# Sandwich layer on 8 cores: another order in the key prefix, and 49 matmuls of a zeroed tile

### Which function is being tuned?

```python
x = x + layernorm(attn(layernorm(x)))
x = x + layernorm(ffn(layernorm(x)))
...
# attn, x: (4, 2048, 2048), 8 heads, chunks of 128 tokens
q = x @ Wq;  k = x @ Wk * scaling
gk = log_sigmoid(x @ Wkg1 @ Wkg2 + bkg2) / 16
v = x @ Wv;  g = x @ Wg + bg
# per head: S_t = exp(gk_t) * S_{t-1} + k_t^T v_t;  o_t = q_t S_t
o = silu(g) * layernorm(o);  return o @ Wo
...
# ffn: Hadamard transform, 8-bit activations, ternary weights, all 8192 wide
return h_bitlinear(silu(h_bitlinear(x, w_gate)) * h_bitlinear(x, w_up), w_down)
```

### What was edited?

TensorE's list: 28 matmuls of a zeroed tile (`warm_t`, written once by VectorE, in the memory of a buffer that is used later) stand ahead of the first transposes, 5 behind them, 12 ahead of the first key product, and 4 behind the transposes of chunk 1. They write a PSUM bank that the next product there overwrites, and nobody reads them. The first key product, the second half of chunk 0's second gate product and chunk 0's suffix sums now stand ahead of chunk 1's transposes. The key weights' loads 2 and 3 are issued ahead of the load of chunk 1. On ScalarE, a cast of key weights or an absolute sum now stands between `gate_ln` and `decay`, where it stood behind `decay` and `x_rstd`. The second half of chunk 6's key product goes into bank 0, so that the last three products use banks 1, 0 and 1.

```diff
+    warm_t = AT("warm_t", [128, 640], BF16, O_M)
...
+    def kp_bank(n, half):
+        return 0 if (n, half) == (6, 1) else half
...
-            if n >= 1:
-                t.wait_ge(s_kpe[half], n)
+            if (n, half) == (6, 1):
+                t.wait_ge(s_kpe[0], 8)
+            elif n >= 1:
+                t.wait_ge(s_kpe[half], n - (n == 7 and half))
             for j in range(16):
-                mm = t.matmul(out=ps[half][:, 0:512], lhsT=xT[:, j, c * 128:(c + 1) * 128],
+                mm = t.matmul(out=ps[kp_bank(n, half)][:, 0:512], lhsT=xT[:, j, c * 128:(c + 1) * 128],
...
+        def keep_busy(n):
+            for _ in range(n):
+                t.matmul(out=ps[1][:, 0:512], lhsT=warm_t[:, 0:128], rhs=warm_t[:, 128:640],
+                         start=True, stop=True)
+
+        t.wait_ge(s_set, 1)
+        keep_busy(28)
+        t.wait_ge(s_kc, 1)
         x_transposes(0)
+        keep_busy(5)
         t.wait_ge(s_kc, 2)
         gate1(0)
-        t.wait_ge(s_set, 1)
         t.wait_ge(s_kc, 5)
         gate2(0, 0)
-        x_transposes(1)
-        gate1(1)
         gate2(0, 1)
         suffix(0, 0)
         suffix(0, 1)
+        keep_busy(12)
+        k_prefix(0, 0)
+        x_transposes(1)
+        keep_busy(4)
+        gate1(1)
         for n in range(8):
             if n:
                 x_transposes(n + 2)
             if n < 7:
                 gate2(n + 1, 0)
-            k_prefix(n, 0)
+            if n:
+                k_prefix(n, 0)
...
-        t.wait_ge(s_kpe[0], 8)
+        t.wait_ge(s_kpe[1], 7)
...
         # VectorE
         t1_copy(0)
+        cast_wk(v.tensor_copy, v, 2)
         x_stats(1)
         x_norm(1)
-        cast_wk(v.tensor_copy, v, 2)
-        t1_copy(1)
-        x_stats(2)
         for n in range(8):
             if n == 0:
+                k_decay(0, 0)
+                x_stats(2)
+                t1_copy(1)
                 x_norm(2)
-                k_decay(0, 0)
...
         # ScalarE
         cast_wk(cast, s, 1)
-        x_rstd(1)
         gate_ln(0, 0)
-        x_transposed(1)
         gate_ln(0, 1)
         cast_wk(cast, s, 3)
-        x_rstd(2)
         decay(0, 0)
         decay(0, 1)
+        x_rstd(1)
+        x_transposed(1)
+        x_rstd(2)
         for n in range(8):
...
             if n == 0:
                 x_transposed(2)
+                x_rstd(3)
+            elif n < 3:
+                cast_wk(cast, s, 3 + 2 * n)
+            else:
+                sum_some(1)
             if n < 7:
                 decay(n + 1, 0)
                 decay(n + 1, 1)
-            if n == 0:
-                x_rstd(3)
             x_rstd(n + 4)
-            if 1 <= n < 3:
-                cast_wk(cast, s, 3 + 2 * n)
-            elif n >= 3:
-                sum_some(1)
...
         # DMA queue of SyncE
-        load_wk(0)
-        load_wk(1)
+        for i in range(4):
+            load_wk(i)
         load_x(1)
-        load_wk(2)
-        load_wk(3)
```

More of the change, by code:

```diff
@@ L760, in tensor_program @@
     def tensor_program(t):
-        t.wait_ge(s_kc, 1)
         def x_transposes(n):
@@ L1216, in vector_program @@
             v.memset(tile[:], 1.0)
+        v.memset(warm_t[:], 0.0)
         for i, val in enumerate(CVALS):
@@ L1250, in k_decay @@
             v.wait_ge(s_dec, w + 1)
-            v.tensor_tensor(out=kp[:, c, half * 512:(half + 1) * 512], in0=ps[half][:, 0:512],
+            v.tensor_tensor(out=kp[:, c, half * 512:(half + 1) * 512], in0=ps[kp_bank(n, half)][:, 0:512],
                             in1=dec_of(n, half)[:], op=OP.mult).then_inc(s_kpe[half], 1)
```

### What does the profiler show before the change?

One profiled execution on the slowest core, in us unless ns is written; L12 is line 12 of the kernel. 1 busy time (PEld: TensorE's weight loads), 2 busy tenths in 40 slices (PEclk: granted clock), 3 DMA queues, 4 the chain that ended last, 5 costly groups with the idle time before them and its releaser, 6 DMA issues.

```text
span 2208.6 us, 30482 instructions; the slowest of 8 cores (2198.6 to 2208.6 us)
## 1 busy us (share of the span) xinstructions
PE 2081.0 (94%) x10264; PEld 972.6 (44%) x10264; DVE 1294.9 (59%) x1838; ACT 1202.8 (54%) x1308; POOL 91.3 (4%) x156
## 2 busy tenths in 40 slices
PE   4889999999889988999999999999998999999998
PEld 2444445555434443444444444444443444444443
DVE  4656053555635857554444668779977898584002
ACT  3643674443535577887776455554755676763000
POOL 1000000000000001000000000000001011110000
PEclk9999999999999999999999999999999999999999
DMA  8779699979967278899888889888967698884223
GB/s 283 229 216 284 195 237 261 228 203 198 222 152 208 79 247 287 300 341 334 305 302 296 293 309 326 305 312 280 329 221 248 226 326 281 281 300 134 77 77 115
DMA packets 95781, 543.69 MB, mean 246 GB/s; under 512 B 11341, under 2 KB 11597, under 8 KB 41358
## 3 DMA queue, kind: packets, MB, share of 16 engines
q1 hardware_dynamic: 62574, 441.23, 59.2%
q0 software_dynamic: 14768, 67.22, 13.4%
q10 hardware_dynamic: 18288, 33.30, 5.0%
HBM read 533.41 MB, written 41.94 MB: 261 GB/s over the span
## 4 chain that ended last, share of the span: by engine, by line
PE 78%; DVE 8%; issue 5%; DMA 5%; ACT 4%; DVEq 0%; ACTq 0%; SPq 0%; POOLq 0%
PE ps L1161 34%; PE ps L1169 19%; PE ps L925 4%; PE ps L946 4%; PE ps L1030 3%; PE ps L891 3%; PE ps L866 2%; PE ps L816 2%; PE ps L903 2%; PE ps L1090 1%; DMA wfb<-wut 1%; DMA wq_s<-wq 1%; PE ps L1103 1%; DMA xin<-x_pre 1%; ACT xT L1846 1%
## 5 line engine op out<-in xcount | busy, mean ns | idle before, releaser
L1161 PE MATMUL ps<-xq,tq 128*128 128x512 bf16 x4096 | 898.5, 381 | 2.0 <-DVE tq L1509 1.9
L1161 PEld LDWEIGHTS ps<-xq,tq 128*128 128x128 fp8e4 x4096 | 401.2, 98 | 490.3 <-issue 14.5
L2022 ACT ACTIVATE wfb<-wfb,is_col 128x2048 int8<-128x2048 f32 x192 | 382.8, 1997 | 131.0 <-DMA wfb<-wut 97.3
L1169 PE MATMUL ps<-tq,P 128*128 128x512 fp8e4 x1920 | 423.4, 381 | 3.9 <-DMA tq<-tern_d 3.7
L1823 ACT ACTIVATE wfb<-wfb 128x2048 f32<-128x2048 f32 x173 | 329.4, 1905 | 136.7 <-DMA wfb<-wdt 57.7
L1169 PEld LDWEIGHTS ps<-tq,P 128*128 128x128 bf16 x1920 | 188.0, 98 | 233.4 <-issue 9.4
L1509 DVE TENSOR_SCALAR tq<-wfb 128x2048 fp8e4<-128x2048 int8 x177 | 215.9, 1221 | 59.3 <-ACT wfb L2022 59.0
L1767 DVE TENSOR_TENSOR P<-ps,bc_g 128x512 f16<-128x512 f32 x128 | 88.0, 687 | 130.4 <-PE ps L1161 130.4
L2135 ACT ACTIVATE sig_scr<-P 128x512 f16<-128x512 f16 x128 | 78.5, 622 | 154.7 <-DVE P L1767 151.9
L1774 DVE SCALAR_TENSOR_TENSOR P<-ps,s,P 128x512 f16<-128x512 f32 x128 | 95.0, 748 | 94.0 <-PE ps L1161 93.6
L1030 PE MATMUL ps<-wo_s,P_T 128*128 128x512 bf16 x512 | 116.1, 387 | 3.5 <-DVE P_T L1352 2.1
(11 more groups left out here) (225 smaller groups left out, 2081.4 us busy)
## 6 DMA issues: line engine op xcount, KB each, us to landing
wfb<-wgt SPq DMA_DIRECT2D x128, 1024.0 KB, 8.9
wfb<-wut SPq DMA_DIRECT2D x128, 1024.0 KB, 9.9
wfb<-wdt SPq DMA_DIRECT2D x128, 1024.0 KB, 8.4
tq<-tern_d ACTq DMA_DIRECT2D x79, 256.0 KB, 2.9
tern_d<-tq POOLq DMA_DIRECT2D x49, 256.0 KB, 7.6
tern_gu<-tq POOLq DMA_DIRECT2D x48, 256.0 KB, 7.7
tq<-tern_gu ACTq DMA_DIRECT2D x48, 256.0 KB, 6.5
xin<-x_pre SPq DMA_DIRECT2D x8, 1024.0 KB, 8.5
```

The source lines that it names most:

```text
L1161: mm = t.matmul(out=ps[k % 4][:, 0:512], lhsT=tq[e.slot][:, j, :], rhs=xq[g][:, j, :], start=(j == 0), stop=(j == 15))
L1169: mm = t.matmul(out=ps[bank][:, 0:512], lhsT=XQ_DST[2 + g][k4][:, kk * 512 + tok * 128: kk * 512 + tok * 128 + 128], rhs=w[:, kk * 512:(kk ...
L2022: s.activation(out=w.bitcast(I8T)[:, 0:D], in_=w, func=AF.Copy, scale=is_col[:, m:m + 1]).then_inc(s_wsc, 1)
```

### How fast was the old version?

| | before |
|---|---|
| time, median of three | 2209.26 us |
| profiled execution: time, span of its slowest core | 2210.1 us, 2208.6 us |
| spans of the eight cores | 2198.6 to 2208.6 us |
| TensorE busy, share of the span | 2081.0 us, 94% |
| VectorE busy | 1294.9 us, 59% |
| ScalarE busy | 1202.8 us, 54% |
| moved by DMA | 543.69 MB, mean 246 GB/s |
| first of 40 slices of the span (55 us each): TensorE, VectorE, ScalarE, DMA in tenths | 4, 4, 3, 8 |
| the other 39 slices: TensorE in tenths | 8 or 9 |

### Faster or slower?

The kernel now needs 0.64% less time.

| | before | after |
|---|---|---|
| time, median (six executions each) | 2209.15 us | 2195.30 us (2193.43 to 2196.71) |
| ratio, 95% interval | | 0.9936 [0.9923, 0.9949] |
| profiled execution, span of the slowest core (core 4 in both) | 2208.6 us | 2192.5 us |
| TensorE busy | 2081.0 us | 2090.4 us |
| first matmul of the state stage, mean of 8 cores | 143.6 us | 129.3 us |

The kernel is 13.9 us faster. The last row but one is the end of the prefix: the matmuls that build the state `Z` start when the last key product is done. On the mean core that point moved by 14.3 us, about what the time moved by. Executions in which one die's cores ran at a lower clock, longer by up to 320 us, are left out of every median, range and interval here.

A forecast was written before the change was run, and what follows sets the result against it. In the first 142 us TensorE often waits for a chain through VectorE, ScalarE and loads; behind it TensorE is nearly always busy. Start 5, steady chunks and casts 7, banks 2: 14 us, 11 kept, giving 2198 us, range 2190 to 2207.

The forecast's parts named there:

- sum of 14 us: Whole prefix: 5 us from the start, 7 us from steady chunks and two casts, 2 us from alternating banks at the end.
- reserve: Behind the prefix: 11 of the 14 us kept, as weight sums on VectorE and their loads may take some back.
- What the prefix saves reaches the end: First 142 us: TensorE often waits there and is nearly always busy behind it, so time saved should reach the kernel's end.
- The steady chunks: Second-half key products 12.0 us apart: ScalarE's 1.8 us weight sum moves into its wait for TensorE; 1.2 us for each of four chunks.
- the two casts: ScalarE in the prefix: two casts counted with 2 us, within the 7 us counted together with the steady chunks.
- The start: First key product near 26 us and 2.0 us shorter, chunk 1 back 4 to 6 us, transposes at 43 to 45; 5 us.
- the way to the other side: Prefix: chunk 1 and successors slip by two loads, casts block on late weights; ends some 5 us later, 2214 us; slower 0.06.
- The added matmuls: TensorE at the start: they fill waits and keep the clock up; at most 12 delay the key product by a microsecond or two.
- The bank change: End of the prefix: alternating banks takes away two waits for an evacuation, near 1 us each, 2 us together.

### Why was the prediction right, and where two of its terms were wrong?

The main cause is ScalarE's order. In the prefix, a cast of key weights or an absolute sum of weights, 1.9 us, used to stand between a chunk's decays and the copies of the next transposes; behind the copies stands the gates' logarithm, for which TensorE idled 1.60 us in each steady chunk on core 4. Moved ahead of the decays, the cast or sum falls into time in which ScalarE waits for TensorE, and TensorE's wait is gone. With that alone the kernel before went from 2209.8 to 2197.8 us, and with that alone taken out of the change it went from 2195.3 to 2206.3 us: 12.0 and 11.0 of the 13.9 us.

- Forecast: 2198 us (2190 to 2207), 11 us faster. Measured: 2195.3 us, 13.9 faster. The direction and the range held. That the sum of 14 us, before a reserve of 3, came so near the mark was luck: a start counted with 5 us gave nothing that shows, and ScalarE's order, counted with 7 us, gave 11 to 12.
- "What the prefix saves reaches the end": right, within a few microseconds. The end of the prefix moved by 14.3 us on the mean core and the time by 13.9; with ScalarE's order alone it was 12.3 and 12.0 us, with that order put back 3.2 and 3.5. On core 4 the state stage took 2.4 us back at first (the keys behind it start at 202.3 for 211.5 us, a gain of 9.2 after 11.6), but its span is 16.1 us shorter in the end; where the other 6.9 us come from was not followed. Over the runs nothing was given back that shows, so the reserve for weight loads behind the prefix was not needed.
- The steady chunks and the two casts, counted with 7 us, were too small. The mechanism forecast for them held, and their size did not. The period of the steady chunks fell from 12.0 to 10.2 us, so 1.8 us a chunk and not 1.2: TensorE's own work in a period, which I took for the new limit, is 10.2 us by the chain after the change (3.56 + 0.43 + 0.89 + 0.22 + 3.46 + 0.43 + 0.22 + 0.99). The two casts were counted with 2 us together. From chunk 2's first-half key product to chunk 3's, where the first of them fell, core 4 took 11.4 us and then 8.4, so the stretch of one cast gave 3.0 us: its 1.9 us, and about 0.8 us since TensorE, waiting less, ran chunk 4's first gate product in 1.06 us where it took 1.88.
- The start, counted with 5 us, is the step that failed. The key product did come early (27.3 us, forecast near 26) and was 2.0 us shorter, as forecast. But chunk 1's statistics went back by 6.9 us and not by 4 to 6, and chunk 3's transposes, forecast at 43 to 45 us, came at 47.8 (49.5 before). What I did not follow was the next chunks' loads. There are two buffers, so chunk 3's load waits until chunk 1 is normalized, which began at 31.4 us where it did at 24.5, and it stands in one queue ahead of two loads of key weights. On core 4 it was issued at 32.8 us, 25.9 before, and the queue ran dry for it. These are the issues of chunk 3's load and of the two behind it (start, length), and then the stretch from 30 to 36 us (from:to, length, then busy time of TensorE, its weight loads, VectorE, ScalarE and GpSimd, granted clock, DMA share, GB/s), before and then after:

```profile
25.92 0.33 SPq L2248 DMA_DIRECT2D xin<-x_pre  x1
26.29 1.29 SPq L2274 DMA_DIRECT2D wk_f<-wk  x2
...
30.00:36.00 6.00, 4.13 (x19) 1.68 (x18) 3.46 (x7) 3.91 (x7) 0.00 (x0) 1.00 0.99 343
```

```profile
32.84 0.33 SPq L2264 DMA_DIRECT2D xin<-x_pre  x1
33.21 0.91 SPq L2290 DMA_DIRECT2D wk_f<-wk  x2
...
30.00:36.00 6.00, 3.86 (x25) 2.34 (x22) 5.03 (x9) 2.27 (x4) 0.00 (x0) 0.75 0.49 180
```

- The loads lost half of that stretch; in the kernel before, the DMA share fell (to 0.41) only from 48 to 54 us, when chunk 4's load had landed. After the change chunk 4's load, issued behind them at 39.25 us, landed 11.7 us later; chunk 4's statistics began at 51.1 us on core 4 where they began at 49.2 before, and ScalarE's copies of chunk 3, which stand behind chunk 4's statistics in its list, at 54.6 us where they began at 52.6. The chain of waits of core 4 after the change runs through just these. That is the way to the other side that the prediction named, chunk 1 and its successors slipping by the loads, but on the mean core it took back only what the start had won. With the start of before and the other two parts kept, the kernel took 2195.1 us, the same as the whole change. That the dry queue is the reason is read from the traces; a start with the early key product and without the gap was not tried.
- The added matmuls were counted as harmless and as the source of 2 us at the first key product. Without them the first key product took 5.31 us and the kernel 2195.8 us: no difference that shows, since chunk 1's transposes wait for VectorE until after it has ended either way. How far they hold TensorE's clock up behind the key product differs by core. On core 4 the transposes at 33.0 us and 47.8 us, behind waits of 2.14 and 1.00 us, took 1.87 us, the pace of the lower level (1.2 GHz), where sixteen of them take 1.05 us at the upper one (2.4 GHz); the granted clock of 42 to 48 us is 0.60 there. On core 0 the same transposes, at 32.6 and 46.8 us, took 1.05 us, and without the added matmuls chunk 1's took 1.05 us on all eight cores. The Trainium skill, page "TensorE: Matmul & The Clock Gate", section "Part 1: The HAM clock gate", says that an idle array falls back to half its clock; core 4's rows agree, and core 0's show that a wait of 1.89 us did not always do it.
- The bank change, counted with 2 us: right. Two waits of 1.0 us went; 1.9 us at the end of the prefix between two runs that differ in the banks alone.

### What carries over to other kernels?

Look in each engine's list for work that nobody waits for soon and that stands right ahead of something that the bottleneck waits for; if the same engine idles elsewhere in the round, move it there. Before filling a faster engine's gaps or starting one product earlier, ask what is on the chain: here a product that started 7.9 us earlier and ran 2.0 us shorter gained nothing, since the chunks behind it waited for loads that the same edit had pushed back. A load whose buffer is not free holds up all the loads that stand behind it in the same list: here two loads of key weights went out at 33.2 us in place of 26.3, and the DMA share fell from 0.99 to 0.49 for 6 us.

### What did the runs show of the hardware that was not expected?

With the new order of loads the cores fell into two groups. Chunk 4's statistics began at 47.2 to 48.0 us on cores 1, 3, 5 and 6, and at 50.8 to 51.1 us on cores 0, 2, 4 and 7: one of each pair 0-1, 2-3, 4-5, 6-7. The later ones are those whose very first load came in later (statistics from 8.0 us on, against 6.7 to 7.0). With the start of before, and ScalarE's order and the banks of the change, they spread over 47.3 to 49.9 us without two groups. The same two groups, again one of each pair but with other cores late, stand in the run without the added matmuls (46.1 to 48.5 and 50.1 to 51.2 us) and in the one with ScalarE's order put back, so no core is late by its place. After the change the end of the prefix is at 127.1 to 128.0 us on the early four cores and at 130.8 to 131.8 on the others, where it was at 128.3 to 131.1 with the start of before, and the late four have the longest spans: the start's gain reaches only the cores that do not set the time. The Trainium skill, page "HBM Reference", section "Specifications (TRN2)", says that the two cores of a pair share the bandwidth of their memory; that one of each pair is late fits it, but no run here loaded one core of a pair alone, and why one comes first was not measured.

The granted clock in the profile can't be taken alone at the start of a run. In the kernel before, the stretches up to 40 us are shown at 1.00 on core 4, while the sixteen transposes at 26.1 us took 1.86 us and those at 41.2 us took 1.06 us. Here the lengths of the matmuls say which level it was.
